# The low parts of six LayerNorm batches formed on GpSimd instead of VectorE

## What was changed

VectorE forms the low parts of batches 0 to 7 as before. GpSimd, once it has issued its 48 raw gathers, forms those of batches 8 to 13, each after its high part and after the low part before it, and then waits for the table as before. VectorE's loop over the batches is unrolled; its low parts of the last two batches, which stood behind other work, are gone.

```diff
 RAW_BATCHES = RAW_GROUPS * CHUNKS // RAW_TILES
 ROW_SLOTS = SLOTS - 1
+POOL_LOW = 8
...
                     bass.IndirectOffsetOnAxis(ap=raw_idx[:, c:c + 1], axis=0)).then_inc(row_in[SLOTS - 1], 16)
+            def low(b, k):
+
+                lone_wait(hi_ready, b + 1)
+                lone_wait(lo_ready, b)
+                hi_lo = ln_t[k % T_BUFFERS].rearrange("p (t c) -> p t c", c=2 * D)
+                pool.tensor_tensor(hi_lo[:, :, D:2 * D], ln_x[k].rearrange("p (t d) -> p t d", d=D),
+                                   hi_lo[:, :, 0:D], ALU.subtract).then_inc(lo_ready, 1)
+
+            for b in range(POOL_LOW, LN_BATCHES):
+                low(b, b % LN_BUFFERS)
             wait_table(pool)
...
             def ln_batch(i, k):
                 moments(i, k)
-                if not (first(i) and k < 2):
+                if 2 <= i * LN_BUFFERS + k < POOL_LOW + 2:
                     low(i * LN_BUFFERS + k - 2, (k - 2) % LN_BUFFERS)
...
-            over_batches(v, ln_batch)
+            for b in range(LN_BATCHES):
+                ln_batch(b // LN_BUFFERS, b % LN_BUFFERS)
             last = LN_BATCHES - 1
             lone_wait(feat_ready, (last - LN_BUFFERS + 1) * LN_TILES)
             for s in range(LN_STEPS):
                 scale_step(last, last % LN_BUFFERS, s)
-            low(last - 1, (last - 1) % LN_BUFFERS)
...
             raw_moments(0)
-            low(last, last % LN_BUFFERS)
```

## What the kernel has to compute

```python
# x (12500, 256) float32; src, dst (200000,) int32, dst sorted
def gnn(feat, weight1, src, dst):
    agg = jax.ops.segment_sum(feat[src], dst, num_segments=12500)
    return jax.nn.relu((agg + feat) @ weight1)
x = x + gnn(layernorm(x), weight1, src, dst)
tokens = layernorm(x)
# moe: softmax router, top 2 of 8 experts, weights normalized
#   h = gelu(tokens @ w1[e] + b1[e]);  out += combine[:, e] * (h @ w2[e] + b2[e]),  out starts as tokens
x = x + moe(tokens)
```

## Baseline

| | before |
|---|---|
| time, median of 3 (lowest to highest) | 2102.17 us (2100.52 to 2102.18) |
| profiled execution: own time, span | 2101.42 us, 2099.6 us |
| busy share PE, PEld, DVE, ACT, POOL | 88%, 75%, 76%, 36%, 72% |
| last raw gather begins | 75.77 us |
| high part of batch 8 ends, low part of batch 8 begins | 76.16 us, 78.42 us |
| low parts, VectorE (L517) | 14, 1990 to 2026 ns each |
| first table gather begins | 119.29 us |

### Profiler output for the unedited kernel

How to read it: one execution, slowest core, us unless ns; L and a number is a source line. 1 busy time by engine, 2 the same in 40 slices (tenths; PEclk the granted TensorE clock), 3 DMA queues, 4 the chain that set the end, 5 groups by cost and what they waited for, 6 DMA issues and landing times.

```text
span 2099.6 us, 54768 instructions
## 1 busy us (share of the span) xinstructions
PE 1848.0 (88%) x13356; PEld 1566.5 (75%) x13357; DVE 1592.2 (76%) x4413; ACT 759.9 (36%) x1576; POOL 1508.1 (72%) x1577
## 2 busy tenths in 40 slices
PE   0034999999999999999999999999999999899899
PEld 0003888888888888888878878778878788778778
DVE  8887787877877777777777777777767767667666
ACT  5755333333333333333333333333333333333234
POOL 7357777777777777777777777777777777777750
PEclk9986999999999999999999999999999999999999
DMA  7855455555544554544444444444444444444430
GB/s 288 313 156 152 141 152 143 145 142 142 145 140 140 145 145 141 141 140 143 142 140 137 138 140 135 135 140 135 137 136 136 139 130 135 135 132 130 135 107 16
DMA packets 211691, 302.81 MB, mean 144 GB/s; under 512 B 90040, under 2 KB 157648, under 8 KB 211664
## 3 DMA queue, kind: packets, MB, share of 16 engines
q0 software_dynamic: 75264, 205.62, 34.0%
q1 hardware_dynamic: 116288, 66.48, 11.2%
q10 hardware_dynamic: 20112, 30.41, 4.2%
HBM read 263.31 MB, written 39.06 MB: 144 GB/s over the span
## 4 chain that ended last, share of the span: by engine, by line
POOL 41%; PE 35%; issue 15%; DVE 4%; DMA 2%; ACT 1%; POOLq 1%; DVEq 0%; SPq 0%; ACTq 0%
POOL arena L401 37%; PE sums L856 9%; PE ps_h_even L888 6%; PE ps_y_odd L904 5%; PE ps_h_odd L888 5%; PE ps_y_even L904 5%; POOL raw L401 4%; PE ps_t L930 2%; DMA arena<-in_x 1%; DVE stats L464 1%; PE ps_t L940 1%; DVE stats L497 1%; ACT arena L1064 1%; DVE arena L517 0%; DMA feature_table<-arena 0%
## 5 line engine op out<-in xcount | busy, mean ns | idle before, releaser
L401 POOL DMA_INDIRECT arena<-feature_table,idx x1372 | 1310.7, 955 | 460.3 <-issue 409.8
L856 PE MATMUL sums<-arena,onehot 128*128 128x512 f16 x1708 | 443.3, 389 | 111.3 <-issue 39.5
L586 DVE SCALAR_TENSOR_TENSOR onehot<-node_wide,tile_base,dst_f 128x512 f32 x491 | 359.2, 748 | 104.3 <-issue 62.0
L856 PEld LDWEIGHTS sums<-arena,onehot 128*128 x1708 | 157.7, 99 | 268.4 <-issue 153.6
L1089 ACT ACTIVATE ps_h_even<-ps_h_even,b_sb 128x256 f32<-128x256 f32 x400 | 162.2, 444 | 532.0 <-PE ps_h_even L888 532.0
L1089 ACT ACTIVATE ps_h_odd<-ps_h_odd,b_sb 128x256 f32<-128x256 f32 x400 | 161.9, 444 | 518.4 <-PE ps_h_odd L888 518.4
L695 DVE TENSOR_TENSOR hid_lo<-ps_h_odd,hid_hi 128x512 fp32r<-128x512 f32 x200 | 138.1, 691 | 116.9 <-ACT hid_hi L1094 115.0
L695 DVE TENSOR_TENSOR hid_lo<-ps_h_even,hid_hi 128x512 fp32r<-128x512 f32 x200 | 137.6, 688 | 103.1 <-ACT hid_hi L1094 101.4
L888 PE MATMUL ps_h_even<-tok_hi,w_hi 128*128 128x256 f32 x800 | 194.4, 325 | 6.6 <-issue 5.1
L888 PE MATMUL ps_h_odd<-tok_hi,w_hi 128*128 128x256 f32 x800 | 190.3, 319 | 1.1 <-issue 1.1
L711 DVE SCALAR_TENSOR_TENSOR base_acc<-ps_y_even,comb,base_acc 128x256 f32<-128x256 f32 x402 | 174.6, 476 | 10.9 <-DVE comb_parts L689 10.8
(11 more groups left out here) (142 smaller groups left out, 3615.3 us busy)
## 6 DMA issues: line engine op xcount, KB each, us to landing
arena<-feature_table,idx POOLq DMA_INDIRECT x1372
out<-acc_out ACTq DMA_DIRECT2D x51, 256.0 KB
arena<-in_x SPq DMA_DIRECT2D x14, 896.0 KB, 7.3
feature_table<-arena ACTq DMA_DIRECT2D x14, 896.0 KB, 7.4
edge_sums<-staged SPq DMA_DIRECT2D x98, 128.0 KB
self_rows<-feature_table SPq DMA_DIRECT2D x49, 256.0 KB
agg<-edge_sums SPq DMA_DIRECT2D x49, 256.0 KB
x<-in_x SPq DMA_DIRECT2D x49, 256.0 KB
```

What stands on the lines that cost most here:

```text
L401: pool.indirect_dma_start(into, None, table, bass.IndirectOffsetOnAxis(ap=idx[:, c:c + 1], axis=0)).then_inc(row_in[u], 16)
L586: v.scalar_tensor_tensor(onehot[:, bass.ds(at, CHUNKS * P)].rearrange("p (c n) -> p c n", n=P), node_wide[:, 0:P].unsqueeze(1).to_broadcas ...
L856: mm = pe.matmul(sums[:, bass.ds(b, 2 * D)], onehot[:, bass.ds(a + j * P, P)], row, start=(first and j == 0), stop=False, skip_group_check ...
```

## On the chip

Run time stayed within half a per cent, up by 0.25%.

| | before | after |
|---|---|---|
| time, median of 11 (lowest to highest) | 2101.12 us (2099.95 to 2103.03) | 2106.83 us (2105.0 to 2107.99) |
| ratio to before (95% interval) | | 1.0025 (1.0017 to 1.0032) |
| span of the profiled execution | 2099.6 us | 2104.9 us |
| first table gather begins | 119.29 us | 124.68 us |

A forecast was written before the change was run, and what follows sets the result against it. The prediction took the start of GpSimd's table gathers, after the last table store, to bound the run. At 4.0 us per GpSimd low part the last low part ends 1.5 us later; forecast 2103.7 us, range 2100.8 to 2108.5.

The forecast's parts named there:

- the end moves one for one with GpSimd's first table gather: From GpSimd's first table gather to its last: it idles only in fixed 0.3 us issue pauses, 410 us in all.
- GpSimd's time for one low part: GpSimd's subtraction per batch: at least VectorE's 2.0 us, at most 4.5 from the iotas' column rate; 4.0 used.
- The sum for the tail: Batches 12 and 13: 1.1 us wait removed, slower engine paid twice; last low part ends at 115.2, not 113.7, 1.5 later.
- VectorE is not what the last steps wait for: Last steps before the table gathers: the high part of batch 12 waits for a store, so VectorE's freed time shortens nothing.
- the 12 us off VectorE: VectorE: six low parts of 2.0 us taken away; a faster run needs this to shorten the chain by over 4 us.
- The way to slower that the prediction named: GpSimd's low parts at 6 us: those of 10, 12 and 13 delay by 2 + 2 + 3.5 us, run about 2110 us.
- Batch 8 costs nothing: First low part on GpSimd: no delay, as the last raw gather begins at 75.77 and the high part ends at 76.2.
- No change within 0.2%: Whole run: time the same within 0.2%, chance 0.75, against faster 0.05 and slower 0.20.

## Looking back

### Why the prediction held its range and came out too small

The main cause of the loss: each time GpSimd subtracts (3.57 us, two inputs from SBUF, the on-chip memory that holds the tiles), the next small VectorE instruction with two inputs, or a small tensor_scalar, stops until the subtraction ends. Three such stops, 3.48, 2.89 and 3.30 us for instructions of about 0.16 us, held up VectorE's scales, and ScalarE's normalized rows (the features) of batch 12 began at 103.9 us instead of 98.7. With each of GpSimd's subtractions replaced by two writes in the same place, 3.24 us together, they began at 98.6 us and the kernel took 0.9994 (0.9985 to 1.0004) of the time before; with the subtraction it took 1.0025 (1.0017 to 1.0032).

Point by point:

- The forecast that the end moves one for one with GpSimd's first table gather was right: the gather came 5.39 us later (119.29 to 124.68), the span grew by 5.3 us and the pauses between issues stayed (409.8 and 409.7 us).
- GpSimd's time for one low part, bounded at 2.0 to 4.5 us and taken as 4.0, measured 3.57 us. The estimate of 3.9 us by the Trainium skill (GPSIMD Engine Reference, section 3.1) was over 0.3 us too long for this form, with fp32 and fp16 inputs and an fp16 output.
- The sum for the tail, from the high part of batch 12 to the first gather, was 1.5 us, and 1.54 us was measured. That is luck in part: the step was 0.4 us shorter than taken, twice, and three gaps made up for it for which the sum had 0.1 us in all: 0.27 us from ScalarE's end to GpSimd's start, twice, and 0.49 us from the end of the low part of batch 12 to the high part of batch 13, with the issue of a store between.
- The step that failed: "VectorE is not what the last steps wait for", with the high part of batch 12 left at 103.64 us. In the profile before it waited for a store by 1.41 us only. After the change it began at 107.49 us, 3.85 us later, because VectorE's scales came 5.2 us later and used up the 1.41 us. With GpSimd's low parts limited to batches 8 to 11 it began at 107.94 us. The sum had no term for what one engine's instruction does to another engine's instruction without a signal between them. It took the 12 us off VectorE as pure relief.
- About that term: VectorE began the moments of batch 11, after a wait for its load of x, at 80.0 us, 0.9 us earlier than before. From there to the scales of batch 12 the stops added 0.4 + 3.3 + 2.7 + 3.1 = 9.5 us over normal instructions (the first, beside the low part of batch 8, was short because VectorE had been waiting for that load), two low parts that had stood there gave 3.8 us back, and the next load cost 0.2 us more. That makes 5.9 less 0.9, 5.0 us, and 5.2 was measured.
- Why the relief was worth nothing: with the writes in place of the subtraction, and so no low parts and hardly a stop on VectorE ahead of these scales, it waited 6.7 us for loads of x from 76 to 105 us, where it had waited 0.8 us before, and the features of batch 12 came 0.1 us earlier.
- The way to slower that the prediction named, a low part of 6 us on GpSimd, did not happen. The slower end came by another way: 5.4 us at the first gather, where that way had 7.5.
- "Batch 8 costs nothing" was near: its low part ended at 80.9 us, where it had ended at 80.4, and its stop of VectorE is the 0.4 us above.
- The range (2100.8 to 2108.5 us) held 2106.83 us, but the loss, 1.5 us forecast, was 5.7 us by the medians. "No change within 0.2%", with a chance of 0.75, was missed narrowly if at all: the ratio says 0.25% slower, and its interval, 0.17 to 0.32%, has 0.2% inside it.

What spoke for the stops before the run: the Trainium skill (SBUF — State Buffer, section Who interferes with whom) says that VectorE and GpSimd share a pair of ports under an exclusive lock, that a VectorE instruction with two SBUF inputs contends with a GpSimd instruction that reads SBUF and not with one that only writes, and that whoever issues first keeps the pair. The traces agree: the small instructions with two inputs stopped beside the subtraction (3.30 and 3.48 us), and sixteen of them that began during a write did not (0.15 to 0.17 us). The same section says that tensor_scalar and cast can enter modes in which they contend with GpSimd. No row shows the mode; a stop of such instructions the traces do show: a tensor_scalar stopped for 1.55 us beside a write, and once the order was the other way round, with a cast of VectorE under way and a subtraction of 4.63 us in place of 3.57.

Two counter-tests bound the cause. With six such subtractions added on spare tiles, and VectorE keeping all its low parts, the kernel took 1.0084 (1.0067 to 1.0101) of before and its gathers began 17.5 us later, although nothing that forms the table waits for them by a signal. With GpSimd's work limited to batches 8 to 11 the gathers began at 123.68 us and the kernel took 1.0016 (1.0006 to 1.0025) of before; with 12 and 13 alone they began at 121.09 us and it took 1.0006 (0.9996 to 1.0016). So most of the loss comes from the batches whose low parts seemed to have slack. How it splits is good to about 1 us only, since each such time is read from one execution, and with 12 and 13 alone the high part of batch 12 began 1.16 us earlier than before although the work ahead of it was the same.

Cutting each subtraction into seven does not repair it. The stops shrank to 0.6 us and the high part of batch 12 came 2.96 us earlier than with whole subtractions, but the two last low parts took 3.0 us more, and the ratio to before was 1.002 (1.001 to 1.0029).

### What to carry to other kernels

Before moving elementwise work from VectorE to GpSimd, look at what VectorE runs meanwhile: if it is a chain of small instructions with two SBUF inputs or of tensor_scalar, each GpSimd instruction that reads SBUF can stop that chain for its own length (for tensor_scalar a write did it too), and a move that frees 2.0 us can cost 3. Count such a stop as a dependence, at the full length of GpSimd's instruction, and check the slack of what hangs on the chain (here 1.4 us). Check as well whether the time that is freed would only be spent in another wait, as here for loads. In a trace the sign is a tiny instruction that lasts microseconds and ends with an instruction of the other engine, while the waits of the engine that runs it show nothing.

### What the runs showed of the hardware

- A subtraction of 128x1792 (fp32 and fp16 in, fp16 out) takes 3.57 us on GpSimd and 1.99 us on VectorE. One of 128x256 takes 0.67 us on GpSimd, which gives (3574 - 670) / 1536 = 1.89 ns a column and about 0.19 us besides, an estimate from these two; a write of 128x1792 fp16 takes 1.59 us.
- VectorE's statistics (one input) ran beside the subtraction without loss, 0.43 us. So did ScalarE: in the kernel after its seven normalizations of 128x256 took 3.53 us beside one subtraction (3.55 us where none ran), and a copy of 128x1792 took 1.70 us beside one that was added on spare tiles.
- The stop lasts until GpSimd's instruction has ended: 3.3 us beside one of 1,792 columns, 0.6 us beside one of 256.
- It goes both ways. A subtraction that began 0.15 us after one of VectorE's low parts of 2.02 us took 5.32 us in place of 3.57, among those added on spare tiles.
